# A recommendation tower on one core: buffers and loads regrouped, and the order of the work in each step changed

**Trace summary.** One profiled execution on the slowest core, in us unless ns is written; L12 is line 12 of the kernel. 1 busy time (PEld: TensorE's weight loads), 2 busy tenths in 40 slices (PEclk: granted clock), 3 DMA queues, 4 the chain that ended last, 5 costly groups with the idle time before them and its releaser, 6 DMA issues.

```text
span 199.2 us, 5369 instructions
## 1 busy us (share of the span) xinstructions
PE 151.8 (76%) x2251; PEld 107.6 (54%) x2251; DVE 110.1 (55%) x256; ACT 69.6 (35%) x190; POOL 103.2 (52%) x113
## 2 busy tenths in 40 slices
PE   0272508768599759597999979799998979957974
PEld 0172405355335446256787754678775567835563
DVE  0748981277505464568666665866676586551220
ACT  2005301245005366415336342533724253352021
POOL 7777787777777777777778777772000000000000
PEclk9999999999889999999999999999999999999999
DMA  5993545233224451111111111110000000000000
GB/s 156 303 196 83 162 121 140 53 99 101 61 88 113 108 177 30 25 29 26 30 30 29 28 30 26 30 30 15 3 3 0 3 0 3 3 0 3 0 3 0
DMA packets 7157, 11.66 MB, mean 59 GB/s; under 512 B 2397, under 2 KB 2653, under 8 KB 7038
## 3 DMA queue, kind: packets, MB, share of 16 engines
q1 hardware_dynamic: 3806, 7.91, 13.7%
q0 software_dynamic: 3328, 3.41, 9.1%
HBM read 11.31 MB, written 0.00 MB: 57 GB/s over the span
## 4 chain that ended last, share of the span: by engine, by line
PE 47%; DMA 23%; DVE 10%; ACT 9%; issue 6%; SPq 3%; ACTq 0%; DVEq 0%
DMA wl<-wlt 17%; PE po L427 7%; DMA mw<-wlt 6%; PE pv L380 5%; PE po L527 4%; PE pq L339 4%; PE pg L395 4%; PE po L459 4%; PE po L451 3%; PE po L471 3%; ACT sq L626 3%; DVE tt L815 3%; PE pw L359 3%; PE pv L427 2%; DVE znt L846 2%
## 5 line engine op out<-in xcount | busy, mean ns | idle before, releaser
L314 POOL DMA_INDIRECT emb<-table,idx x104 | 100.5, 966 | 31.8 <-issue 31.4
L805 DVE TENSOR_REDUCE vary<-sq 128x16 f32<-128x512 f32 x32 | 20.4, 680 | 23.3 <-ACT sq L626 23.3
L359 PEld LDWEIGHTS pw<-sel,emb 128*128 128x128 f32 x128 | 20.2, 201 | 21.7 <-DVE emb L797 16.4
L359 PE MATMUL pw<-sel,emb 128*128 128x192 f32 (+4 forms) x128 | 23.3, 328 | 9.6 <-DVE emb L797 9.5
L626 ACT ACTIVATE sq<-pv 128x512 f32<-128x512 f32 x32 | 17.3, 593 | 27.3 <-PE pv L380 27.2
L785 DVE TENSOR_TENSOR prod<-pq,emb 128x384 f32<-128x384 f32 (+1 forms) x16 | 9.4, 588 | 24.2 <-PE pq L339 24.2
L815 DVE TENSOR_TENSOR tt<-pv,invy 128x512 f32<-128x512 f32 x32 | 20.6, 686 | 0.5
L339 PE MATMUL pq<-g,embt 128*128 128x128 f32 x104 | 16.2, 297 | 6.1 <-ACT embt L609 5.8
L339 PEld LDWEIGHTS pq<-g,embt 128*128 128x128 f32 x104 | 13.7, 201 | 10.2 <-ACT embt L609 10.2
L638 ACT ACTIVATE zq<-pg 128x144 f32<-128x144 f32 x16 | 4.7, 291 | 33.5 <-PE pg L395 33.5
L380 PE MATMUL pv<-wt,wvf 64*128 64x512 f32 x64 | 16.3, 589 | 0.0
(11 more groups left out here) (137 smaller groups left out, 200.7 us busy)
## 6 DMA issues: line engine op xcount, KB each, us to landing
wl<-wlt SPq DMA_DIRECT2D x8, 256.0 KB, 5.3
emb<-table,idx POOLq DMA_INDIRECT x104, 3.1
w1s<-w SPq DMA_DIRECT2D x5, 256.0 KB
mw<-wlt SPq DMA_DIRECT2D x3, 256.0 KB, 8.7
b_sb<-pack_b SPq DMA_DIRECT2D x1, 648.5 KB, 4.9
mw<-wlt SPq DMA_DIRECT2D x16, 34.0 KB
dts<-denset SPq DMA_DIRECT2D x1, 512.0 KB, 7.5
w2s<-w SPq DMA_DIRECT2D x1, 512.0 KB, 3.4
```

What stands on the lines that cost most here:

```text
L314: pool.indirect_dma_start(emb[:, k, :], None, table, bass.IndirectOffsetOnAxis(ap=idx[:, k:k + 1], axis=0)).then_inc(gathered[u], 16)
L359: mm = pe.matmul(pw[(t * UPT + mm_) % 2][:, (lo - UR * mm_) * PR:(hi - UR * mm_) * PR], lhs, sel[:, c, lo - b0:hi - b0, :].rearrange("p j ...
L805: dve.tensor_reduce(vary[u % 2][:, s * UR:(s + 1) * UR], sq[:, s, :].rearrange("p (b q) -> p b q", q=PR), AX.X, ALU.add).then_inc(vary_rea ...
```

**Timings so far.**

| what | value |
|---|---|
| median of 3 runs | 200.93 us (198.52 to 202.59) |
| profiled execution: time / span | 201.15 us / 199.2 us |
| granted TensorE clock, mean | 0.991 |
| busy: PE / DVE / ACT / POOL | 151.8 / 110.1 / 69.6 / 103.2 us |
| PE busy in 100 to 110, 120 to 130, 130 to 140 us | 9.82, 8.88, 9.89 us |
| first bias matmul of steps 0, 1, 2 | 37.85, 45.15, 58.58 us |
| last load of wl complete, its first product on PE | 53.3 us |
| mean of one: products L785, its sum L789 (DVE) | 588, 586 ns |
| std_y L632, its reciprocal L812 in the timeline | 0.32, 0.34 us |
| TensorE in the timeline: quadratic L339 / contract L359 / shuffle L410 / transposes L330 of one unit | 0.83 / 1.31 / 0.48 / 0.55 us |
| normalise L837 (DVE) | 0.68 us |
| top1_dense L451 of one tile | 2.05 us |
| top2 L471 of the last tile | 1.80 us |
| flat_linear L427 of the last tile | 4.57 us, from 182.73 us |
| layer norm statistics of the last tile: L829 (DVE), std_o L661 (ACT) start | 187.32, 188.28 us |

**Reference program.**

```python
# e: for each of 512 rows, 26 embedding rows of 64 numbers, looked up in 26 tables
e = jnp.stack([tbl_f[ids[:, f]] for f in range(26)], axis=1)      # [512, 26, 64]
x = layer_norm(dense_t @ Wd.T, gd, bd)                            # [512, 128]
y = layer_norm(jnp.einsum('bnd,ed->bne', e, Ws), gs, bs)          # over the 128 of e
y = jnp.einsum('bne,pn->bep', y, Wsi)
y = layer_norm(y, gsi, bsi)                                       # over the 32 of p
T = jnp.concatenate([x[:, None, :], jnp.swapaxes(y, 1, 2)], axis=1)   # [512, 33, 128]
Z = jnp.einsum('bnd,bmd->bnm', T, T)
z = layer_norm(Z[:, TRIL_I, TRIL_J] @ Wl.T, gl, bl) * mask        # 512 wide, 384 in use
h = jnp.concatenate([z, dense_t], axis=1)
h = jnp.maximum(h @ W_top1 + b_top1, 0.0)                         # 512
h = jnp.maximum(h @ W_top2 + b_top2, 0.0)                         # 256
return h @ W_top3                                                 # [512, 1]
```

**Modification.** TensorE's list in a step: transposes of unit i+2 now stand first, quadratic right behind expand, and the shuffle of unit i stands at the end of step i (before, it stood in the middle of step i+1). VectorE does the products of unit i+2 ahead of scale_y. Gram and Z's output have one PSUM bank instead of two; the freed bank, ph, holds the sums of top1, top2 and top3, so that po serves flat_linear alone. The tile's later layers are spread over other steps, top1 in step k=3 of the next tile and top2 another one or two steps later. The share of the dense inputs in top1 is computed for all 512 rows ahead of the loop (dense_rows, in steps -2 and -1), kept in dsum with the bias, and added by VectorE (for the last tile, by a product with the identity). The merged flat weights come as two plain loads (wb, mw), are scaled by two factors and added; wl's eight loads follow one after another. Several setup pieces of VectorE move from ahead of the loop into its first steps, and some buffers share memory.

```diff
+        dsum = sb("dsum", [P, KH, B])
+        wb = sb("wb", [P, NK, MAXD])
...
-        pg = [ps(f"pg{i}", [P, 512]) for i in range(2)]
+        pg = ps("pg", [P, 512])
         po = ps("po", [P, 512])
+        ph = ps("ph", [P, 512])
...
@@ loads
+            sp.dma_start(w1s[:, KD:KW, :], w1[:, KD:KW, :]).then_inc(ld_wr, 16)
...
             for g in range(NG):
                 if g:
                     sp.wait_ge(ld_wl, 16 * g)
                 sp.dma_start(wl[:, g, :], wlt[:, g, :]).then_inc(ld_wl, 16)
-                if g == 0:
-                    sp.wait_ge(placed, 16 * 4)
-                if g == NG // 2:
-                    sp.wait_ge(wrapped, 16 * (NM - 1))
-                for n in range(4 * (g % 4), 4 * (g % 4) + 4):
...
@@ TensorE
+            def dense_rows(o):
+                if o == 0:
+                    pe.wait_ge(ld_wr, 16)
+                for c in range(KR):
+                    mm = pe.matmul(d_bank(o), w1s[:, KD + c, o * P:(o + 1) * P], dts[:, c, :],
+                                   start=(c == 0), stop=(c == KR - 1))
+                mm.then_inc(dense_done, 1)
...
             for i in range(-2, NU + 1):
                 t, k = i // UPT - 1, i % UPT
+                if 0 <= i + 2 < NU:
+                    transposes(i + 2)
                 if 0 <= i < NU:
                     expand_bias(i)
                     expand(i)
+                if 0 <= i + 2 < NU:
+                    quadratic(i + 2)
                 if 0 <= i + 1 < NU:
                     contract(i + 1)
-                if t > 0 and k == 0:
-                    top3(t - 1)
-                if 0 <= t < NT - 1 and k == 2:
-                    top1(t, 0)
-                if 0 <= i - 1 < NU:
-                    shuffle(i - 1)
...
+                if 0 <= t and k == 0:
+                    flat_linear(t, 0)
+                if 0 <= t and k == 1:
+                    flat_linear(t, 3)
+                    flat_linear(t, 4)
+                if 0 < t and k == 2:
+                    top2(t - 1, 2)
+                    top2(t - 1, 3)
+                if 0 <= t and k == 3:
+                    top1(t, 0)
+                    top1(t, 1)
+                if i in (2, 3):
+                    zx_weights(2 * i - 4)
...
                 if 0 <= i < NU:
                     gram(i)
+                if i in (-2, -1):
+                    dense_rows(2 * i + 4)
+                    dense_rows(2 * i + 5)
                 if 0 <= t and k == 0:
                     flat_linear(t, 2)
...
+                if 0 <= i < NU:
+                    shuffle(i)
+            flat_linear(NT - 1, 3)
+            flat_linear(NT - 1, 4)
+            top2(NT - 2, 0)
+            top2(NT - 2, 1)
+            top2(NT - 2, 2)
+            top2(NT - 2, 3)
+            top1_dense()
             z_transposes(NT - 1)
+            top3(NT - 2)
             top1(NT - 1, 0)
...
@@ ScalarE, step i
+                if 0 <= i + 2 < NU:
+                    embt_copy(i + 2)
                 if 0 <= i < NU:
                     squares(i, 0)
                     squares(i, 1)
...
                 if 0 <= i < NU:
                     zq_base(i)
+                if 0 <= i < NU:
+                    z_copy(i)
+                    zx_copy(i)
...
+            relu2(NT - 2)
             std_o(NT - 1)
...
@@ VectorE, step i
                 if 0 <= i < NU:
                     var_y(i, 0)
                     var_y(i, 1)
...
-                if 0 <= t < NT - 1 and k == 1:
+                if 0 <= t and k == 2:
                     normalise(t)
+                if 0 <= i + 2 < NU:
+                    products(i + 2)
                 if 0 <= i < NU:
                     scale_y(i, 0)
                     scale_y(i, 1)
-                if 0 <= t < NT - 1 and k == 1:
-                    znt_scale(t)
                 if 0 <= i + 2 < NU:
-                    products(i + 2)
+                    scale_rows(i + 2)
                 if 0 <= i < NU:
                     zq_merge(i)
-                if 0 <= i + 2 < NU:
-                    scale_rows(i + 2)
+                if i == -2:
+                    spread_wsi_rest()
+                if i == -1:
+                    merge_mask()
+                if i == 0:
+                    z_weights()
+                if i == 1:
+                    merged_scales()
+                if i == 3:
+                    merge_weights()
```

More of the change, by code:

```diff
@@ L59 @@
 NQ = 4
[L60 to L61 removed]
+ZX_PARTS = 4
+GP = NG // ZX_PARTS
 GSL = 2 * UR // 4
@@ L175, in build @@
         oinv = sb("oinv", [P, 1])
[L176 to L180, removed]
+        yrow = wl[0:1, 6, :]
+        zs = [dts[:, i, :].rearrange("p (g b) -> p g b", b=TILE) for i in range(2)]
+        xn = sq[:, 0, :].rearrange("p (t e) -> p t e", e=E)
+        h1p = wl[:, 1, :].rearrange("p (o b) -> p o b", b=TILE)
+        h1 = wl[:, 2, :].rearrange("p (o b) -> p o b", b=TILE)
+        h2 = wl[:, 3, 0:H2].rearrange("p (o b) -> p o b", b=TILE)
+        zn = wl[:, 4, 0:USED]
+        znt = wl[:, 5, 0:USED].rearrange("p (c b) -> p c b", b=TILE)
         pq = ps("pq", [P, 4 * P])
@@ L262, in _ @@
                 at = PR * ((q + 1) % 4)
-                sp.dma_start(mw[PR * q:PR * q + PR, 0:n, :], wlt[at:at + PR, lo:lo + n, :]).then_inc(placed, 16)
+                sp.dma_start(wb[PR * q:PR * q + PR, 0:n, :], wlt[at:at + PR, lo:lo + n, :]).then_inc(placed, 16)
+            sp.dma_start(wb[3 * PR:P, NK - 1, :], wlt[3 * PR:P, NG - 1, :]).then_inc(placed, 16)
+            for q in range(4):
+                lo = 0 if q < 3 else 1
+                at = PR * ((q + 1) % 4)
+                sp.dma_start(mw[PR * q:PR * q + PR, 0:NK, :], wlt[at:at + PR, lo:lo + NK, :]).then_inc(merged, 16)
+            sp.wait_ge(placed, 16 * 5)
+            for r in range(NM - 1):
+                at = PR * ((r + 1) % 4) + NM
+                sp.dma_start(wb[r:P:PR, 0:NK, :], wlt[at:at + NM, (r + 1) // 4, :].rearrange("(g q) d -> q g d", q=4)
+                             ).then_inc(merged, 16)
             for g in range(NG):
@@ L267, in _ @@
                 sp.dma_start(wl[:, g, :], wlt[:, g, :]).then_inc(ld_wl, 16)
-                if g == 0:
-                    sp.wait_ge(placed, 16 * 4)
-                if g == NG // 2:
-                    sp.wait_ge(wrapped, 16 * (NM - 1))
-                for n in range(4 * (g % 4), 4 * (g % 4) + 4):
[L273 to L282, removed]
             sp.wait_ge(ld_wl, 16 * NG)
-            for c in range(KW):
+            for c in range(KD):
                 if c:
@@ L401, in shuffle @@
                 pe.wait_ge(zq_ready, u + 1)
[L402 to L405, removed]
+                if u:
+                    pe.wait_ge(z_ready, u)
+                    pe.wait_ge(zx_ready, u)
+                out = z_out()
                 for q in range(4):
@@ L412, in shuffle, with flat_linear @@
                 mm.then_inc(shuffled, 1)
-            def flat_linear(t, part):
-                if part == 0:
+            def flat_linear(t, g):
+                if g == 0:
                     pe.wait_ge(z_ready, UPT * (t + 1))
[L418 to L421, removed]
-                    else:
[L423 to L430, removed]
+                    if t:
+                        pe.wait_ge(znt_ready, t)
+                    else:
+                        pe.wait_ge(setup_a, AS["wx"])
+                        pe.wait_ge(setup_v, V["mw"])
+                if g < NK:
+                    pe.matmul(po[:, :], zs[t % 2][:, g, :], mw[:, g, :], start=(g == 0), stop=False)
+                else:
+                    pe.wait_ge(zx_ready, UPT * (t + 1))
+                    pe.matmul(po[:, :], zx[:, t * TILE:(t + 1) * TILE], mw[:, g, :], start=False, stop=True
+                              ).then_inc(o_done, 1)
             def z_transposes(t):
@@ L434, in z_transposes, with top1_dense @@
                 for c in range(KD):
-                    mm = pe.transpose(o_bank(t)[:, c * P:(c + 1) * P], zn[:, c * P:(c + 1) * P], pa("ident"))
+                    mm = pe.transpose(po[:, c * P:(c + 1) * P], zn[:, c * P:(c + 1) * P], pa("ident"))
                 mm.then_inc(znt_done, 1)
[L440 to L453, removed]
+            def top1_dense():
+                t = NT - 1
+                pe.wait_ge(prod_ready, NU)
+                pe.wait_ge(wt_ready, NU)
+                pe.wait_ge(t_ready, 2 * NU)
+                for o in range(KH):
+                    pe.matmul(h1_sums(t, o), pa("ident"), dsum[:, o, t * TILE:(t + 1) * TILE], start=True, stop=False,
+                              skip_group_check=True)
             def top1(t, o):
@@ L457, in top1 @@
                     pe.wait_ge(znt_ready, t + 1)
+                    if t == 0:
+                        pe.wait_ge(ld_w1, 16 * KD)
+                    elif t < NT - 1:
+                        pe.wait_ge(y_ready, t)
                 for c in range(KD):
                     mm = pe.matmul(h1_sums(t, o), w1s[:, c, o * P:(o + 1) * P], znt[:, c, :],
```

(101 more changed lines are left out.)

158 lines of the change are left out of this document (72 added, 86 removed).

**Effect.** Slower: a run takes 5.3% more time than it did.

| | before | changed |
|---|---|---|
| median | 201.56 us (198.52 to 202.59, 4 runs) | 210.77 us (209.45 to 214.96, 4 runs) |
| profiled execution: time / span | 201.15 / 199.2 us | 211.38 / 209.6 us |
| start of step 0, 5, 13, 15 | 37.85, 88.32, 158.51, 173.93 us | 40.93, 91.63, 165.94, 181.67 us |
| from the start of step 15 to the end | 25.3 us | 27.9 us |
| granted clock, mean | 0.991 | 0.910 |

The changed kernel is slower: ratio 1.053, 95% interval 1.034 to 1.072. By the starts of the steps, the 10.4 us between the two spans are 3.1 us up to step 0, 4.7 us between the starts of steps 0 and 15, and 2.7 us behind that. Ratios and intervals leave out the executions that ran over 1.5% above the fastest of their kernel; medians hold all.

The account below looks back on a forecast made before the run. The prediction took a dependent chain inside each step, 9.15 us on average against 8.8, to set the pace. It summed 200.9 + 3 + 1 - 1.5 + 1 = 204 us, lowered to 203.5 us for shorter latencies; 80% range 195.5 to 208.5.

Parts of the forecast that it names:

- A new chain inside each step: Steps 5 to 13: dependent work from bias matmul to next transposes takes 9.15 us on average against 8.8; eight steps lose 3 us.
- Products and their sum stand ahead of the scaling, so gram starts at 6.3 us: Within each step: products and sum take 1.2 us before scaling; gram starts 6.3 us after the bias matmul, before 5.6 us.
- Step 0 should begin near 38 us, and the head gains 1 to 2 us: Before and early in the loop: wide products replace VectorE setup, step 0 starts as before; earlier weight loads gain 1-2 us.
- the removal of the small dense products (6 us): In the loop: top1_dense goes, 2.05 us in each of three tiles, about 6 us.
- The wait for the weights at 53 us: Early steps: weight loads arrive before step 2 needs them, near 57 us, so this wait goes.
- TensorE's waits for the transposed rows: On TensorE: the change takes these waits away; no separate size given.
- relu2 of the third tile holds the last deviation by 1.5 us: At the end, on ScalarE: top2's activation stands ahead of the last deviation and delays the last normalisation by 1.5 us.
- The other side: Whole kernel: fillers overlap the chain better, steps follow TensorE's work at 8.2 to 8.4 us, 195 us; chance of faster 0.24.

**Why the prediction was wrong.**

It forecast 203.5 us with a range up to 208.5 us; 210.8 us was measured. The direction was right, the size was not. The step that failed most is the head: it was to gain 1 to 2 us and lost 3.3 us by the start of step 5. Beside it, the prediction had no term for the clock.

**The main cause.** In the changed kernel TensorE stands still ahead of gram (the products of T) in every step, because the scaling by VectorE is not done, 21.2 us in all against 2.3 us before. The shuffle stands behind gram at the end of the step, where it lengthens the step, and no longer in the middle of the next step, where it would fill that wait; in four steps TensorE also waits ahead of it for the merge of Z, 3.0 us in all. Putting the shuffle and the two copies behind it back into the next step, and nothing else, took the changed kernel from 210.8 us to 192.1 us, 5% under the kernel before (ratio 0.957, 0.944 to 0.969). Of the 17.9 us between the two profiled spans, 12.1 us are idle time of TensorE (51.3 to 39.2 us) and 5.8 us are busy time of the same 2,211 instructions (158.3 to 152.5 us). The idle time ahead of gram fell by 7.4 us (to 13.8 us), that ahead of the shuffle by 3.0 us, to nothing. From step 0 to step 15 the time at half clock fell from 19 to 10 us; the 14 us at half clock ahead of step 0, gone as well, made no difference there (step 0 began at 40.9 and 40.7 us). The place alone is less expensive: the shuffle moved to the end of the step in the kernel before, where TensorE hardly waits ahead of gram and had no idle time to give the shuffle, cost 3.2 us (203.5 against 200.3 us, ratio 1.021, 1.009 to 1.032).

**"A new chain inside each step": right in kind, the sum partly by luck.** The prediction had 9.0 us for an ordinary step and 9.6 us for a normalising one, 9.15 us on average, 3 us lost from step 5 to step 13. Measured were 8.4 to 8.8 us at full clock for all ordinary steps but one, and 10.0 and 10.3 us for the normalising ones, whose last 3 us, from gram on, ran mostly at half clock. The eight steps lost 4.1 us (74.3 against 70.2 us). But 2.6 us of these stand in one ordinary step at half clock, which took 11.2 us where its like took 8.6 us, and at full clock the part from gram on took 0.9 us less in a normalising step. By these numbers the eight steps would have lost next to nothing at full clock (an estimate): the chain was priced some 0.5 us too long in each ordinary step, and the clock, which had no term, made up for it. (The prediction's terms add up to 204.4 us, where it wrote 204 us.)

**"Products and their sum stand ahead of the scaling, so gram starts at 6.3 us": the wrong link.** In ordinary steps gram started 5.9 us behind the bias matmul (the prediction's own terms, 3.2, 1.2 and 1.7 us, add up to 6.1 us). The scaling waits for std_y, the standard deviation, which stands on ScalarE behind the copy of contract's result (in one step the deviation was ready at 134.17 us and the reciprocal began at 134.34 us, right behind the products' sum: they cost it 0.2 us at most). With VectorE's old order the ordinary steps started gram only 0.1 us sooner. In one normalising step gram started 1.1 us sooner, and the rest ran at full clock and not at half, so that the step fell from 10.3 to 8.3 us; in another, partly at half clock, gram started 0.3 us sooner and the step stayed at 9.9 us. The kernel took 206.3 us against 210.8 us, with overlapping intervals. The products were on the path where the normalisation had already pushed them back, and there they cost up to 1.1 us, more than the 0.7 us of the prediction.

**"Step 0 should begin near 38 us, and the head gains 1 to 2 us": the term that failed most.** The prediction set VectorE's setup pieces that leave the head against the dense products that enter it, and called it even. It had priced the removal of the small dense products (6 us) but not the sixteen wide ones. They stand on TensorE's list ahead of step 0 and take 9.4 us there: with them cut from 512 to 64 columns, step 0 began at 37.2 us instead of 40.9 us. Much of their price was that the first ones ran at half rate (1.06 us instead of 0.59 us each): with TensorE kept busy ahead of them by unused products and their full width kept, step 0 began at 38.1 us, where the prediction had it. The 3.7 us that the narrow products gained were gone by the start of step 15 (181.7 us with either width), so the late start is explained by them, but not the total.

The wait for the weights at 53 us did go, but step 5 was still 3.3 us late where the sum had it 1.5 us early: 4.8 us of error, more than any other term. Of these, 3.1 us are the later start of step 0. The other 1.7 us lie in steps 0 to 4, which took 50.7 us against 50.5 us before: the prediction charged the new chain only from step 5 on. With the shuffle put back these five steps took 44.2 us, so the gain was there, and the new order took it back. The prediction also had TensorE's waits for the transposed rows go; they fell only from 5.8 to 4.5 us.

**The clock: a step the prediction did not have.** It counted waits as waits. In the changed kernel the granted clock fell to 0.5 behind some of them; behind 2.35 us of waiting for the scaling and 0.71 us for the merge, an expand took 1.92 us instead of 1.02 us, and that step 11.2 us, where its like later took 8.6 us. With idle stretches filled by unused products, and the shuffle left at the end of the step, the clock was 0.992 and the kernel took 204.4 us. So some 6 of the 9 us above the kernel before go with the clock; by the profiles, 2.8 of them ahead of step 0, 1.4 from step 0 to step 15 and 2.4 from there to the end. The 1.4 us are a lower bound, since the unused products themselves held gram back by about 1.2 us in each of two steps. Less these 2.4 us the kernel would take 202 us at full clock, as the kernel before (an estimate). By this estimate what was lost against the kernel before goes with the clock, and the 10 us that the change could have gained went with the shuffle's place. No run had the shuffle put back and TensorE kept busy at once, so the clock's share in the 18.7 us between the two places stays open. The two causes aren't additive: the shuffle put back takes away part of the waits and about half of the half-clock time of the loop.

The Trainium skill, TensorE: Matmul & The Clock Gate, "HAM oscillation — how this bites in real kernels", says that TensorE is throttled again when it waits for a DMA between bursts, so that the next burst starts slow. The trace agrees as to the slow burst, with 24 us at half clock from step 0 on against 3.6 us before; here the waits in the loop were for VectorE and ScalarE, not for a DMA.

**"relu2 of the third tile holds the last deviation by 1.5 us": right as a wait, the total by another cause.** In the kernel before, the last deviation started 0.96 us behind the last statistics, in the changed kernel 2.30 us. With the shuffle put back it was also 2.30 us; with relu2 then moved behind the deviation, 0.95 us, and from the statistics to the end it took 1.1 us less. But from the start of step 15 to the end the changed kernel took 2.7 us more than the kernel before, and there half clock was the larger part: at full clock, with TensorE kept busy or with the shuffle put back, the same stretch took 25.5 us, against 25.3 us before and 27.9 us in the changed kernel.

**The other side.** The prediction gave 195 us if the fillers overlapped the chain better. That did not come in the changed order, but the changed kernel with the shuffle put back shows that it was one placement away: 192.1 us.

**What to carry to other kernels.**

On an engine that works in order, moving a short dependent piece earlier in the list is not free: ask which wait it could have filled in its old place, and what it waits for in its new one. In this kernel 0.5 us of work a step, in the one place or the other, made 18.7 us. Where a step has a wait, put the previous unit's dependent work there; then count the step as the longer of TensorE's work and the chain, in all its steps and not only the regular ones, and work that is moved out of the loop as work in the head. New waits on TensorE cost a second time when the clock falls behind them, so price a change that adds them with a share of the work at half clock.

**What the runs showed of the hardware.**

In the changed kernel the granted clock fell though no wait in the loop was longer than 2.8 us: in the stretch ahead of the fall TensorE was busy 1.23 of 4.3 us in three pieces. And the clock column can read full where the work is slow. In the head of the changed kernel with the shuffle put back no slice ahead of step 0 shows less than 0.9, yet the eight instructions of the first quadratic took 2.07 us; with TensorE kept busy ahead of them they took 1.16 us, and step 0 began at 38.1 us instead of 40.7 us. In the head of the changed kernel the column showed 0.5 for 14 us, and step 0 began at 40.9 us, only 0.2 us later: there the time at half clock in the records told little of its cost. Nor does the mean over an execution tell its time: of the four executions with TensorE kept busy one took 213.3 us and the others 203.1 to 204.9 us, and the recorded mean of the longest was 1.000. What lengthened that one is open.
